# A binarised 3x3 convolution on eight cores: fewer waits, one group product, and warming matmuls moved earlier

### What is the reference?

```python
x = random normal (8, 32, 384, 384), float32;  W = random normal (32, 32, 3, 3)

def _gn(v, G=16, eps=1e-5):                       # group norm, 2 channels a group
    g = v.reshape(B_, G, C_ // G, H_, W_)
    m = jnp.mean(g, axis=(2, 3, 4), keepdims=True)
    s = jnp.var(g, axis=(2, 3, 4), keepdims=True)
    return ((g - m) / jnp.sqrt(s + eps)).reshape(v.shape)

out = x + conv(sign(_gn(x)), sign(W))             # 3x3, stride 1, padding 1
```

### What does the change do?

The numbers in WARM are how many matmuls on zeros follow a load: 16 behind loads 3, 4, 6 and 7 where 17 stood behind loads 5 to 8; the nine behind the last product stay. The nine small products become one over 18 columns, behind load 8, so `totals` and `scaled_totals` grow from 6 to 22 columns. On VectorE the wait for the previous piece's rows goes; on TensorE the waits for rows, for the lower rows of the piece itself, and the double waits on GpSimd's upper rows go, where later waits cover them.

```diff
-WARM = {5: 4, 6: 5, 7: 4, 8: 4}
+WARM = {3: 6, 4: 5, 6: 3, 7: 2}
 WARM_LAST = 9
...
-        scaled_totals = sbuf("scaled_totals", [128, 2 + 2 * LATE - WHOLE], F32)
+        scaled_totals = sbuf("scaled_totals", [128, 2 * len(loads) - WHOLE], F32)
...
-        totals = psum[:, BANKS - 1, 0:2 + 2 * LATE - WHOLE]
-        early_total, late_totals = totals[:, 0:2], totals[:, 2:]
+        totals = psum[:, BANKS - 1, 0:2 * len(loads) - WHOLE]
+        early_totals, late_totals = totals[:, 0:2 * early], totals[:, 2 * early:]
...
                 elif i:
-                    dve.wait_ge(*rows_are_copied(i - 1))
+
                     dve.wait_ge(*rows_are_copied(i))
...
-            for j in range(early):
+            for j, count in WARM.items():
                 pe.wait_ge(dve_summed, j + 1)
-                pe.wait_ge(act_summed, j + 1)
-                nc.tensor.matmul(early_total, group_matrix, sums[:, 2 * j:2 * j + 2], start=(j == 0), stop=(j == early - 1))
-                warm(WARM.get(j, 0))
+                warm(count)
+            pe.wait_ge(dve_summed, early)
+            pe.wait_ge(act_summed, early)
+            nc.tensor.matmul(early_totals, group_matrix, early_sums, start=True, stop=True)
...
-                    piece = next(i for i, (_, last) in enumerate(signs) if k < last)
-                    if k == signs[piece][0]:
-                        pe.wait_ge(*rows_are_copied(piece))
-                        if piece:
-                            one_block = signs[piece][1] - k == 1
-                            pe.wait_ge(pool_above, piece if one_block else piece + 1)
-                            pe.wait_ge(below_copied, piece)
+
+
                     if k == BLOCKS - 1:
                         pe.wait_ge(last_zeroed, 1)
-                    elif k + 1 == signs[piece][1]:
-                        pe.wait_ge(below_copied, piece + 1)
+                    elif k + 1 in piece_of_first:
+                        pe.wait_ge(below_copied, piece_of_first[k + 1])
+                    if k - 1 in piece_of_first:
+                        pe.wait_ge(pool_above, piece_of_first[k - 1] + 1)
```

More of the change, by code:

```diff
@@ L88, in build @@
         image = matrix_and_image[:, GROUP_COLS:]
-        late_sums = sums[:, 2 * early:2 * len(loads) - WHOLE]
-        totals = psum[:, BANKS - 1, 0:2 + 2 * LATE - WHOLE]
-        early_total, late_totals = totals[:, 0:2], totals[:, 2:]
+        early_sums, late_sums = sums[:, 0:2 * early], sums[:, 2 * early:2 * len(loads) - WHOLE]
+        totals = psum[:, BANKS - 1, 0:2 * len(loads) - WHOLE]
+        early_totals, late_totals = totals[:, 0:2 * early], totals[:, 2 * early:]
         warm_bank = BANKS - 2
@@ L113, in build @@
         data = slice(LEFT_WORDS, PITCH_WORDS)
+        piece_of_first = {first: i for i, (first, _) in enumerate(signs)}
         act_whole, dve_whole = len(loads) - 2, len(loads) - 1
```

### What did one profiled run look like?

How to read it: one execution, slowest core, us unless ns; L and a number is a source line. 1 busy time by engine, 2 the same in 40 slices (tenths; PEclk the granted TensorE clock), 3 DMA queues, 4 the chain that set the end, 5 groups by cost and what they waited for, 6 DMA issues and landing times.

```text
span 127.3 us, 1633 instructions; the slowest of 8 cores (125.2 to 127.3 us)
## 1 busy us (share of the span) xinstructions
PE 60.8 (48%) x622; PEld 37.2 (29%) x622; DVE 72.0 (57%) x97; ACT 61.8 (49%) x67; POOL 20.7 (16%) x51
## 2 busy tenths in 40 slices
PE   0001000000110000169789999999999999992000
PEld 0001000000110000145336556565666666661000
DVE  0031000009900009984659999999999999995000
ACT  4031000009700009964599999999999991000000
POOL 3000000000000000000038776633312321000000
PEclk9999999999999999999999999999999999999555
DMA  4999988979989969899203699999999999999971
GB/s 129 350 299 293 371 278 293 448 278 355 371 278 371 340 209 305 305 334 309 99 3 124 241 392 378 319 347 391 368 334 341 346 319 380 344 355 333 343 256 50
DMA packets 6343, 38.11 MB, mean 299 GB/s; under 512 B 704, under 2 KB 1600, under 8 KB 5440
## 3 DMA queue, kind: packets, MB, share of 16 engines
q1 hardware_dynamic: 6336, 38.01, 88.4%
HBM read 19.14 MB, written 18.87 MB: 299 GB/s over the span
## 4 chain that ended last, share of the span: by engine, by line
DVE 45%; DMA 36%; issue 3%; another core or an unknown queue 3%; ACT 2%; SPq 1%; DVEq 0%; PE 0%; POOL 0%
DMA matrix_and_image<-x_pieces 36%; DVE matrix_and_image L211 29%; DVE sums L178 10%; DVE win_b L201 6%; ACT win_b L237 2%; SPq L164 1%; DVEq L70 0%; PE psum L277 0%; POOL win_a L254 0%; ACT scaled_totals L227 0%; DVEq L197 0%
## 5 line engine op out<-in xcount | busy, mean ns | idle before, releaser
L303 PE MATMUL psum<-win_a,sign_weights 128*64 128x384 fp8e4 x288 | 49.0, 328 | 0.8 <-DVE win_b L201 0.5
L303 PE MATMUL psum<-win_b,sign_weights 128*64 128x384 fp8e4 x288 | 49.0, 328 | 0.0
L178 DVE TENSOR_REDUCE sums<-matrix_and_image 128x1 f32<-128x3072 f32 (+3 forms) x11 | 20.5, 1895 | 42.6 <-DMA matrix_and_image<-x_pieces 42.6
L211 DVE TENSOR_TENSOR matrix_and_image<-psum,matrix_and_image 128x768 f32<-128x768 f32 (+1 forms) x53 | 44.0, 864 | 0.0
L222 ACT ACTIVATE psum<-matrix_and_image 128x3072 f32<-128x3072 f32 (+3 forms) x11 | 17.3, 1571 | 42.3 <-DMA matrix_and_image<-x_pieces 41.9
L237 ACT ACTIVATE win_b<-matrix_and_image,minus_mean 128x1536 fp8e4<-128x1536 f32 (+2 forms) x29 | 37.4, 1346 | 0.0
L303 PEld LDWEIGHTS psum<-win_a,sign_weights 128*64 128x64 bf16 x288 | 29.5, 109 | 19.4 <-DVE win_b L201 6.3
L273 PE MATMUL psum<-sums,matrix_and_image 128*128 128x2 f32 x18 | 4.6, 323 | 53.0 <-DVE sums L178 53.0
L303 PEld LDWEIGHTS psum<-win_b,sign_weights 128*64 128x64 bf16 x288 | 29.5, 109 | 0.0
L255 POOL COPY win_a<-win_b 32x384 int32<-32x384 int32 (+3 forms) x29 | 13.6, 467 | 80.6 <-ACT win_b L237 79.9
L273 PEld LDWEIGHTS psum<-sums,matrix_and_image 128*128 128x128 f32 x18 | 4.4, 287 | 54.3 <-DVE sums L178 43.5
(11 more groups left out here) (13 smaller groups left out, 3.0 us busy)
## 6 DMA issues: line engine op xcount, KB each, us to landing
matrix_and_image<-x_pieces SPq DMA_DIRECT2D x2, 6144.0 KB, 36.6
out_rows<-matrix_and_image SPq DMA_DIRECT2D x18, 384.0 KB, 4.3
out_rows<-matrix_and_image SPq DMA_DIRECT2D x8, 768.0 KB, 6.6
out_rows<-matrix_and_image SPq DMA_DIRECT2D x3, 1536.0 KB, 9.6
matrix_and_image<-x_pieces SPq DMA_DIRECT2D x3, 768.0 KB, 54.5
matrix_and_image<-x_pieces SPq DMA_DIRECT2D x1, 1600.0 KB, 7.5
matrix_and_image<-x_pieces SPq DMA_DIRECT2D x1, 1536.0 KB, 50.4
out_rows<-matrix_and_image SPq DMA_DIRECT2D x4, 192.0 KB, 4.9
```

What stands on the lines that cost most here:

```text
L178: nc.vector.tensor_reduce(total, part, AX.X, ALU.add).then_inc(dve_summed, 1)
L211: nc.vector.tensor_tensor(in_blocks[:, first:end], psum[:, bank:bank + end - first, 0:W], in_blocks[:, first:end], ALU.add).then_inc(added, 1)
L303: done = nc.tensor.matmul(psum[tile * TILE:(tile + 1) * TILE, k % BANKS, 0:W], sign_weights[:, at:at + TILE], window[:, start:start + W], ...
```

### How fast was the old version?

| what | value |
|---|---|
| time, median of 3 runs | 128.05 us (127.54 to 128.59) |
| profiled execution, slowest core (6) | span 127.3 us |
| spans of the eight cores | 125.2 to 127.3 us |
| PE, DVE, ACT, POOL busy | 60.8, 72.0, 61.8, 20.7 us |
| last sum ends; first convolution matmul | 63.2; 65.6 us |
| HBM read, written | 19.14 MB, 18.87 MB |

### Faster or slower?

The kernel now needs 1.1% more time.

| | before | changed |
|---|---|---|
| time, median of 6 runs | 128.03 us (127.54 to 128.6) | 130.06 us (128.41 to 131.2) |
| ratio, 95% interval | | 1.0109 [1.0061, 1.0157] |
| spans of the eight cores, profiled execution | 125.2 to 127.3 us | 125.5 to 129.1 us |

The kernel is slower, by 1.1%.

The account below looks back on a forecast made before the run. From 76 us it took full DMA engines and busy VectorE as the bound, with only TensorE's clock able to move the end: 128.05 us plus 0.75 us (0.9 less 0.15 for waits) gives 128.8 us, range 127.6 to 129.9.

Parts of the forecast that it names:

- The dropped waits save 0.1 to 0.2 us in the ramp: Behind 63 us, where stores have not filled the DMA, dropped waits save hundredths of a microsecond each, 0.1 to 0.2 us in all.
- One product for nine is worth nothing: The nine small products stand in time spent waiting for loads, so merging them gains nothing.
- The clock is down again when the last nine matmuls come: On several cores the nine matmuls behind the last product run at 1.2 GHz, 3.8 us for 2.1 us.
- The clock falls in the idle stretch from 59.3 to 63.2 us: TensorE, after its last warming matmuls, does one short product in some 3.9 us almost idle, so its clock falls.
- The convolution starts 1.4 us later, and 0.3 us of it is taken up: Slower nine matmuls delay the convolution 1.4 us; VectorE's small idle gaps in the ramp absorb 0.3 us, leaving 1.1 us.
- 0.9 us on average, as the slowest core need not be one that falls: At the kernel's end, the 1.1 us delay counts as 0.9 us on average, less 0.15 us for the waits.

### Why the prediction had the direction right and half the size

The main cause of the slower time is where the 16 warming matmuls stand (one fewer than before; the number was not varied by itself), and nothing else in the change. With only them moved in the kernel before, the time rose by 1.9% [1.2, 2.6]; with only them put back in the changed kernel, it was 0.998 of before [0.994, 1.002]. Started some six microseconds earlier (50.22 us on core 0, 56.38 us on core 6 of before), they bring TensorE's clock up to 2.4 GHz at about 54 us on the slowest core, where it had risen at 60 us on the slowest core of before. From then on each takes 0.23 us instead of 0.43, and there are fewer of them, so TensorE was busy for 1.70 us between 56 and 60 us (core 0) where it had been for 4.00 us (core 6 before). The granted clock fell to 0.50 between 60 and 61 us, before the image's mean was known, and was back between 67 and 68 us. In between the nine last warming matmuls took 4.00 us instead of 2.10 and the first convolution matmuls 0.53 instead of 0.32. It is the low clock that counts, and not the nine in TensorE's queue: with the nine left out of the changed kernel, VectorE's last addition still came 54.73 us after the last product, against 54.71 with them and 53.07 before.

Point by point:

- **The dropped waits save 0.1 to 0.2 us in the ramp.** Too much: with the waits alone dropped the kernel took 0.9996 of before [0.9965, 1.0027], and VectorE's last addition came 53.01 us after the last product instead of 53.07. That nothing could come of them in the middle, where VectorE is busy for 34.00 of 34.00 us, held.
- **One product for nine is worth nothing.** Held: with it and the dropped waits, but the warming in its old place, the ratio was 0.998.
- **The clock is down again when the last nine matmuls come.** They ran at the low rate on all eight cores and not on "several" (3.71 to 4.00 us). On seven the clock had fallen again, as forecast; on core 7 it had not risen by then, which the prediction did not consider. Its 16 warming matmuls lie between 50.83 and 59.17 us with gaps of only 0.45, 0.20 and 0.15 us, and the last three and two still took 1.46 and 1.03 us. Why is open: core 5 started at 50.79 us, and its next five took 1.43 us against 2.31 on core 7.
- **The clock falls in the idle stretch from 59.3 to 63.2 us.** Held in place, but the idle stretch is not the whole cause, and there the step failed. On five cores the granted clock fell between the last warming matmul and the last product (core 6 before 60 us, core 0 between 60 and 61), on two more in the slice of the last product. But with four more matmuls put into that very stretch (59.43 us on one core) the clock fell all the same, there between 60 and 61 us, and the kernel was 0.84% over before [0.46, 1.22]. What counts as well is the work ahead of the stretch, which is thin from about 56 us on, because each warming matmul fills 0.23 us at the high clock and 0.43 us at the low one; the prediction counted only the time behind the last warming matmul. With warming kept up behind every load from 3 to 8 (37 matmuls in all) four of the eight cores kept the clock and four lost it, so this account is borne out in part, and how thin the work may be stays open.
- **The convolution starts 1.4 us later, and 0.3 us of it is taken up.** Under-sized: the start moved by 1.90 us (mean over the cores, 4.29 against 2.39 us after the last product). The sum had 3.8 us for the nine (9 x 0.43 is 3.87) and took 0.3 us off for a clock that comes back on the way; they took 4.00 us on six cores, and on no core did the clock come back in time to shorten them by more than 0.3 us. The first addition moved by 2.10 us (5.30 against 3.20), as the first convolution matmuls were slow too. VectorE's last addition came 1.64 us later, so 0.26 us of the 1.90 us was taken up, near the 0.3 us forecast (0.46 us if counted from the first addition).
- **0.9 us on average, as the slowest core need not be one that falls.** Failed, since every core ran its nine matmuls at the low rate; less 0.15 us for waits that saved nothing, the sum came to 0.75 us where the ratio says 1.4 us (1.09% of 128.03). The sum was half of what was measured. The median, 130.06 us, lies above the range's upper end of 129.9 us; before's median times the ratio, 129.4 us, lies inside. The measured 1.1% falls among the changes of over 1%, to which the prediction gave a chance of 0.28 (0.66 went to within 1%), though the interval, 0.6 to 1.6%, reaches to both sides of that line.

The Trainium skill, "TensorE: Matmul & The Clock Gate", section "Wait — 56ns, not 53.3ns?", gives the start-to-start time of matmuls of 512 columns as 426.7 ns at 1.2 GHz and 215.7 ns at 2.4 GHz. The trace agrees: by an estimate from these two figures nine differ by 1.90 us, and they took 4.00 and 2.10 us.

On core 7 after the granted clock reads 1.00 throughout, while its matmuls on zeros took 0.43 us and the nine 4.00 us. The Trainium skill, "TensorE: Matmul & The Clock Gate", section "Seeing it yourself", warns in its caveats on the trace that the records of the clock gate have been seen to be unreliable on trn2. The durations here bear that out, and so does the full clock that is shown from the start.

Two things stay open. How much of VectorE's delay reaches the time is not the same in all pairs: 1.64 us and 1.1% for the change, 1.47 us and 1.9% for the warming alone, 1.66 us and 0.35% without the nine, on a chip where the kernel before was slower; the intervals are 0.4 to 0.7% wide to each side, and no run separates this. And whether the convolution's early matmuls alone or the nine cost more can't be said as a sum: with the nine left out VectorE's last addition came at 54.73 us instead of 54.71, so they are exchanged for one another.

### What carries over to other kernels?

A warming matmul fills half as much time once the clock is up (0.23 us instead of 0.43), so warming is to be counted at the high clock for every stretch behind the rise. In the kernels here that lost no clock, 17 matmuls were packed into the last stretch before the real work; 16 of them started some six microseconds earlier cost 1.1 to 1.9%, and 28 spread from the early start to the end still lost the clock on half the cores. Check the durations of the matmuls, not the granted clock alone, and on all cores: on core 7 of the changed kernel the granted clock read full while the durations were those of 1.2 GHz, with the 28 in place four cores of eight fell, and the slowest core sets the time.

### What did the runs show of the hardware?

The clock did not wait for TensorE to stand still: in the changed kernel with four more matmuls it fell at 60 to 61 us, with 0.54 us of that slice busy and 0.78 us of the slice before, behind 1.28 us of the three before those. In one execution of one kernel (warming kept up to load 8) cores differed: four kept 2.4 GHz and ended within 0.01 us of each other (53.11 to 53.12 us after the last product), four lost it and ended 0.5 to 2.3 us later. Nor does warming with small gaps always raise it: in the changed kernel core 7 stayed at 0.43 us a matmul through 16 of them between 50.83 and 59.17 us, with gaps of 0.45, 0.20 and 0.15 us, and its granted clock read 1.00 all the while. And with the nine matmuls left out the clock stayed at half up to 70 us on core 0, under a convolution that started at 65.25 us and kept TensorE busy for 2.00 us of the last 2.00.
